# Two expert tiles in every step of a fused retention and mixture-of-experts kernel

## The edit

Every step from 7 on has both turns, so the last one, the 41st, is EARLY in step 27, and steps 8, 15 and 22 are now `parted` while step 28 no longer is. `NO_TILES` stays 29 but is now written as `LB - 3`. Step 28 takes the silus of rows 0, 1 and 5 and loads the Gelu table again behind them; step 29 takes those of rows 2, 7, 6 and 4, and only that of row 3 is left in the ending.

```diff
--- before.py
+++ after.py
@@ -129,7 +129,7 @@
         gn_sc = sb("gn_sc", [P, 1])
         gn_d = sb("gn_d", [P, 1])
         gn_bi = sb("gn_bi", [P, 1])
-        table_of = sb("table_of", [P, 4])
+        table_of = sb("table_of", [P, 5])
         eps_sb = sb("eps_sb", [P, 1])
         last_w = sb("last_w", [P, 2 * D])
         uT_sb = sb("uT_sb", [P, S])
@@ -266,8 +266,7 @@
 
 
         EARLY, LATE = range(2)
-        PLACES = [(s, place) for s in range(B - 1, LB) for place in (EARLY, LATE)
-                  if not (place == EARLY and s in (B, B + 7, B + 14))][:TURNS]
+        PLACES = [(s, place) for s in range(B - 1, LB) for place in (EARLY, LATE)][:TURNS]
         assert len(PLACES) == TURNS
 
         def turn(l, t, place):
@@ -345,9 +344,9 @@
         LAST_LAYER = LB - B
 
 
-        NO_TILES = PLACES[-1][0] + 1
+        NO_TILES = LB - 3
         ENDING = LB - 3
-        assert NO_TILES <= ENDING
+        assert PLACES[-1][0] < NO_TILES <= ENDING
 
 
 
@@ -923,19 +922,23 @@
                     act.wait_ge(pe_zT, n + 1)
                     act.activation(hT[:, b, :], bank[7][:, :], ACT.Identity, bias=all_par[:, li, LN_B:LN_B + 1],
                                    scale=all_par[:, li, LN_G:LN_G + 1]).then_inc(hT_done, 1)
+                if s == NO_TILES - 1:
+                    for b in SILU[:3]:
+                        silu(b)
                 if s == NO_TILES:
-                    silu(0)
-                if s == NO_TILES:
+                    silu(2)
                     group_sums(s - 1, (s - 1) // B)
-                    silu(1)
-                    silu(5)
+                    silu(7)
+                    silu(6)
                 u_high(s)
+                if s == NO_TILES - 1:
+                    table(ACT.Gelu, 4)
                 if first and t == 0:
                     act.wait_ge(r_top, 1)
                     act.activation(r_lg[:, :, :].rearrange("p t e -> p (t e)"), bank[7][:, 0:TE], ACT.Copy)\
                         .then_inc(logits_out, 1)
                 if s == NO_TILES:
-                    silu(2)
+                    silu(4)
                     return
                 if first and 1 <= t < B - 1:
                     queries(l, t + 1)
@@ -955,12 +958,9 @@
                 u_whole(30)
                 queries(*late(31, 0))
                 layernorm(*late(27, 3))
-                silu(7)
-                silu(6)
                 gate_silu(30)
                 centre_shift(29)
                 affine(29)
-                silu(4)
                 shifted(29, slice(0, S))
                 silu(3)
                 u_whole(31)
```

## The program it belongs to

```python
def block(h, p):                       # 4 layers, on x of 8 x 512 x 128
    r = _retention(h, wk)
    m = r @ w1 + b1
    a, gate = jnp.split(m, 2, axis=-1)
    m = a * jax.nn.silu(gate) @ w2 + b2
    m = _groupnorm1(m, gg, gb)
    y = m + h
    f = jax.nn.gelu(y @ wf1 + bf1_, approximate=False) @ wf2 + bf2_
    return (_layernorm(f + y, lg, lb), None)
...
for e in range(NUM_EXPERTS):           # 8 experts, 128 -> 512 -> 128
    h = jax.nn.gelu(x_flat @ w1[e] + b1[e], approximate=False)
    y = h @ w2[e] + b2[e]
    sel = expert_idx == e
    out = out + jnp.where(sel, expert_w, 0.0)[:, None] * y
...
xn = _layernorm(x, axis=-1)
s = _L0_attn_ref(xn, ...)
g = _silu(_L0_ffn_ref(xn, ...))
x = x + s * g
```

## Where the time went without the edit

| | before |
|---|---|
| median of 3 runs | 482.65 us (482.39 to 484.13) |
| the profiled execution's own time | 487.67 us |
| its span in the profile | 485.9 us |
| PE (TensorE matmul) busy | 466.5 us (96%) |
| PEld (TensorE weight load) busy | 393.5 us (81%) |
| DVE (VectorE) busy | 361.3 us (74%) |
| ACT (ScalarE) busy | 265.1 us (55%) |
| POOL (GpSimd) busy | 265.7 us (55%) |
| share of the chain of waits | PE 80%, DVE 8%, POOL 5% |
| mean granted TensorE clock | 0.985 |

### Its profile

One profiled execution on the slowest core, in us unless ns is written; L12 is line 12 of the kernel. 1 busy time (PEld: TensorE's weight loads), 2 busy tenths in 40 slices (PEclk: granted clock), 3 DMA queues, 4 the chain that ended last, 5 costly groups with the idle time before them and its releaser, 6 DMA issues.

```text
span 485.9 us, 9894 instructions
## 1 busy us (share of the span) xinstructions
PE 466.5 (96%) x3143; PEld 393.5 (81%) x3143; DVE 361.3 (74%) x1305; ACT 265.1 (55%) x562; POOL 265.7 (55%) x306
## 2 busy tenths in 40 slices
PE   6998999998999999999999999999999999999994
PEld 5986767775898898888898898898888897977654
DVE  4678787777677677686777686668786667786897
ACT  3753434444565456654456655465655455649673
POOL 4364578888434654535454445553535555554782
PEclk9799999999999999999999999999999999999998
DMA  9999911011511111111111111110111100034245
GB/s 264 252 136 184 360 36 31 31 35 60 113 56 56 49 66 63 46 54 40 34 66 62 60 41 45 60 62 34 61 39 45 61 35 12 5 108 101 22 44 88
DMA packets 47394, 36.63 MB, mean 75 GB/s; under 512 B 13336, under 2 KB 38752, under 8 KB 47312
## 3 DMA queue, kind: packets, MB, share of 16 engines
q1 hardware_dynamic: 41232, 28.93, 22.9%
q0 software_dynamic: 5440, 6.28, 5.8%
q10 hardware_dynamic: 672, 0.79, 0.5%
HBM read 16.27 MB, written 10.99 MB: 56 GB/s over the span
## 4 chain that ended last, share of the span: by engine, by line
PE 80%; DVE 8%; POOL 5%; issue 2%; DMA 2%; ACT 1%; SPq 0%; DVEq 0%; POOLq 0%
PE bank L1778 11%; PE bank L1659 7%; PE bank L1643 7%; PE pair L1866 6%; PE bank L1880 5%; PE pair L1857 4%; PE pair L1823 4%; PE pair L1868 4%; PE bank L1688 4%; PE bank L1690 4%; PE bank L1689 4%; PE pair L1818 3%; PE bank L1776 3%; PE bank L1716 3%; PE bank L1744 3%
## 5 line engine op out<-in xcount | busy, mean ns | idle before, releaser
L638 POOL TENSOR_TENSOR zhat<-zhat,all_lg 128x512 f32<-128x512 f32 x28 | 37.2, 1329 | 80.7 <-PE bank L1734 74.3
L1778 PE MATMUL bank<-all_f,G_sb 128*128 128x128 f32 x512 | 74.4, 278 | 0.0
L1778 PEld LDWEIGHTS bank<-all_f,G_sb 128*128 128x128 f32 x512 | 68.7, 195 | 1.7 <-issue 1.7
L895 ACT ACTIVATE y_sb<-bank,gn_bi,gn_sc 128x512 f32<-128x512 f32 x29 | 22.5, 777 | 83.1 <-DVE gn_bi L1479 83.1
L868 ACT ACTIVATE uT_h<-bank 128x512 fp32r<-128x512 f32 x30 | 17.9, 597 | 85.3 <-PE bank L1744 85.3
L1643 PEld LDWEIGHTS bank<-moe_w,h_T 128*128 128x128 f32 x312 | 39.6, 191 | 13.8 <-issue 13.8
L480 POOL TENSOR_TENSOR ln_rs<-ln_ve,half_neg 128x4 f32<-128x4 f32 x31 | 32.8, 1058 | 29.9 <-DVE ln_ve L1008 29.7
L765 ACT ACTIVATE h_T<-bank,w_t 128x128 f32<-128x128 f32 x156 | 44.4, 371 | 5.3 <-PE bank L1659 5.3
L689 POOL DMA_INDIRECT y_rows<-yt,slot_info x39 | 40.7, 1044 | 11.1 <-POOL yt L686 11.1
L825 ACT ACTIVATE G_sb<-bank,all_par 128x512 f32<-128x512 f32 x62 | 41.4, 693 | 5.6 <-PE bank L1716 3.1
L1659 PE MATMUL bank<-xtT,w_t 128*128 128x128 f32 x312 | 43.3, 282 | 0.1
(11 more groups left out here) (231 smaller groups left out, 1237.1 us busy)
## 6 DMA issues: line engine op xcount, KB each, us to landing
w_t<-moe_w SPq DMA_DIRECT2D x39, 258.0 KB
x_slots<-moe_w SPq DMA_DIRECT2D x1, 2515.5 KB, 20.6
xt<-x_slots SPq DMA_DIRECT2D x39, 64.0 KB, 1.8
x_sb<-in_L_attn_x SPq DMA_DIRECT2D x8, 256.0 KB, 5.9
moe_w<-in_L_ffn_w SPq DMA_DIRECT2D x1, 2048.0 KB, 19.9
moe_w<-y_rows SPq DMA_DIRECT2D x8, 256.0 KB, 5.2
out<-in_L_attn_x SPq DMA_DIRECT2D x1, 1536.0 KB
out<-moe_w POOLq DMA_DIRECT2D x6, 256.0 KB, 4.7
```

The costliest lines, as they stand in the source:

```text
L638: pool.tensor_tensor(zhat[:, b % 2, :, :], zhat[:, b % 2, :, :], all_lg[:, li, :].unsqueeze(1).broadcast_to([P, C, D]), ALU.mult)\
L1778: last = mm(dst, G_sb[:, k, at_c], all_f2[:, n // B, k, :], start=False, stop=k == 1)
```

## Timing with the edit

Run time went up by 0.62%.

The changed kernel takes 485.76 us (median of 12, 485.44 to 490.54), the kernel before 482.75 us (median of 12, 482.39 to 484.51): a ratio of 1.0062, 95% interval 1.004 to 1.0084, or 3.0 us slower.

A forecast was written before the change was run, and what follows sets the result against it. TensorE was taken to bound the kernel where the change acts; +4.95 us in the middle less 3.7 at the end gave +1.2 us, so 483.8 us, 8 times in 10 between 481.4 and 486.0.

The forecast's parts named there:

- The price in the middle: Steps 8, 15 and 22: each gets one EARLY turn worth 1.65 us, together +4.95 us.
- What the end gives back: Steps 27 to 29: 42.10 us before, 13.8 and twice 12.3 after, 38.4 us in all, or -3.7 us.
- The silus out of the ending: Ending: silus leaving it bring nothing, as ScalarE stood 1.18 us waiting for TensorE just behind them.
- The silus in step 28: Step 28: its three silus, with a table there and back, fit ScalarE's idle time before the copy of u.
- The other side: Steps without tiles stay full, two more steps have the cheaper product in parts, silus free the ending: faster, 481.5 us.

## Looking back

### Why the prediction was right on the direction and short on the size

**The main cause.** The three turns went from the end of the run, where taking them out frees only part of their time, into steps in which TensorE is full (in the changed kernel it is busy for all 168 us from 132 to 300 us). The kernel pays for three EARLY turns there, 1.67 us in step 8 (against a kernel that leaves out that turn alone), 1.64 in step 15 and 1.63 in step 22, together 4.94 us. It gets back 3.07 us in steps 27 to 29, since TensorE then waits for VectorE and ScalarE (2.20 us idle in these stretches, 0.91 before). That is +1.87 us. The silu of row 4, once early, adds 1.09 us in the ending. The sum is 2.96 us; measured were 485.76 - 482.75 = 3.01 us. That the two agree so closely is partly chance, as the price in step 8 comes out between 1.67 and 2.00 us, depending on which two traces are compared. With the turns alone the kernel took 484.89 us, and with the whole change but the silu of row 4 it took 484.66.

**What was said of the time.** I gave 483.8 us, 8 times in 10 between 481.4 and 486.0. The 485.76 us lie inside, 0.24 us from the upper end, and only because the range was wide: two terms of the sum were off in the same direction, by 0.6 and 1.1 us. A loss of more than 0.5% had a chance of 0.23 and a time within 0.5% had 0.65; the measured ratio is 1.0062, with 1.004 to 1.0084 as its interval.

**The price in the middle: right.** I took 1.65 us for an EARLY turn from the two kinds of step, three times 4.95 us; the traces show 4.94.

**What the end gives back: the term was sized 0.6 us too large,** 3.7 us where 3.07 came. I wrote 13.8, 12.3 and 12.3 us for steps 27 to 29; they took 14.40, 12.58 and 12.22, which is 0.8 us more. (The three together took 42.27 us before; my 42.10 mixed rows of the chain that begin at different points of the product, and this takes 0.17 us off the error.) Of this 0.60 us are in step 27 and 0.28 in step 28. In step 27 I subtracted the opening half at its full 1.0 us from a full step. But a wait stood behind it: TensorE may write the bank for the Gelu stage only when ScalarE has read the gate from it, which came 0.82 us late. With the EARLY place of step 8 alone left out again, step 27 did that opening half and still took 14.40 us. The same with the closing half behind L1880: it keeps TensorE busy for 0.89 us and cost 0.13, as it for the most part fills the wait for u. That kernel, which also has all silus where they were before, took 482.78 us, the time of before.

**The silus out of the ending "bring nothing": this step failed.** I looked only at ScalarE, which waited there anyway, and it gave no time. But the silu of row 4 was also what held GpSimd back by 1.23 us, long enough for VectorE to finish. Once it came early, GpSimd's product ran beside VectorE's pair on rows 6 and 7; that pair took 3.41 us instead of 2.32 and delayed the u on which TensorE waits. With this silu alone put back the pair took 2.31 us and the kernel 484.66 us, 1.10 less. The Trainium skill says in "SBUF — State Buffer", section "SBUF: two separate sides", that VectorE with two inputs in SBUF and GpSimd reading SBUF contend for one shared pair of ports: whichever starts first holds it for its whole instruction, and the other blocks. For products of 128x512 on both engines the trace agrees: the pair, with 0.68 us for one product alone, took 2.32 us beside one such instruction of GpSimd and 3.41 us where a second followed at once. For GpSimd's small work on 128x4 elements it doesn't: beside it VectorE's product took 0.69 us.

**The silus in step 28: right.** That the three moved there, with a load of their table and of the Gelu's, fit into ScalarE's idle time is borne out: steps 28 and 29 took 12.58 and 12.22 us with them, 12.56 and 12.22 without.

**The other side** (481.5 us, if the steps without tiles stay as full as the others) didn't come: in those steps TensorE was idle for 2.20 us of 39.20, and the silus did not free the ending but stretched it.

### What to carry to other kernels

- Before work is moved between stages, price it at both places: in the steps where TensorE was full a turn cost 1.65 us, and taking it out of a stage with waits frees only what those waits don't swallow. The second product of one tile keeps TensorE busy for 0.89 us and cost 0.13 us at the end.
- An engine that has nothing to do can still be what keeps two others apart. When an input is made ready earlier, look at who had been waiting for it and what that engine will now run beside.
- When several pieces are moved, undo them one by one to see what each does; here one of the three turns taken from the end gave back 2.81 us there and the other two 0.13 and 0.15.

### What the runs showed of the hardware that was not expected

Products of VectorE with both inputs in SBUF were held up by whole instructions of GpSimd, and the other way round. Three rows of VectorE in the changed kernel:

```profile
402.93 0.69 DVE L1487 TENSOR_TENSOR y_sb<-y_sb,hT 128x512 f32<-128x512 f32 x1 [0.35 <-ACT y_sb L894]
405.67 0.68 DVE L1352 TENSOR_TENSOR y_l<-y_sb,y_h 128x512 fp32r<-128x512 f32 x1
432.55 1.37 DVE L1244 SCALAR_TENSOR_TENSOR gg_sb<-th_sb,gg_sb 128x512 f32<-128x512 f32 x1
```

And what GpSimd ran beside each:

```profile
402.65 1.02 POOL L479 TENSOR_TENSOR ln_rs<-ln_ve,half_neg 128x4 f32<-128x4 f32 x1 [1.10 <-DVE ln_ve L1008]
405.70 1.78 POOL L637 TENSOR_TENSOR zhat<-zhat,all_lg 128x512 f32<-128x512 f32 x1 [2.03 <-ACT zhat L788]
432.10 1.27 POOL L637 TENSOR_TENSOR zhat<-zhat,all_lg 128x512 f32<-128x512 f32 x1 [1.95 <-ACT zhat L788]
```

In the third pair GpSimd began first and kept its 1.27 us, and VectorE's product, which takes 0.69 us at 443.96, took 1.37 and ended 0.55 us behind GpSimd's end (433.92 and 433.37). In the second VectorE began 0.03 us earlier and kept its 0.68 us, and GpSimd's took 1.78 us. In the first GpSimd worked on 128x4 elements only, and VectorE's product was not held up, though it lay within GpSimd's. The pair on rows 6 and 7 ended at 455.66 us, 0.56 us behind GpSimd's L596 (455.10). So about one product's own length is left when GpSimd is done, as if VectorE had stood still until then.

One row doesn't fit this order. In the kernel with the turns alone a single product of VectorE took 2.96 us; the timeline of VectorE there:

```profile
448.08 2.96 DVE L1186 TENSOR_TENSOR xn<-moe_w,all_lg 128x512 f32<-128x512 f32 x1
```

And that of GpSimd:

```profile
448.81 1.67 POOL L573 TENSOR_TENSOR moe_w<-moe_w,htok 128x512 f32<-128x512 f32 x1
```

VectorE's product ended at 451.04 us, again 0.56 us behind the end of GpSimd's (450.48), but its row begins 0.73 us ahead of GpSimd's. In the changed kernel the same two begin 0.73 us apart as well (447.77 and 448.50), and there VectorE's took 0.68 us. What made the difference is not explained by these traces; spans of GpSimd are rough. Little hung on it: the ending's stretch was 11.74 us against 11.52.
